# Linear attention rewritten feature-major, inside a four-stage fp32 kernel

### What does this kernel compute?

```python
q = silu(x @ Wq); k = silu(x @ Wk); v = x @ Wv       # 16 heads of 16 features
q = lrpe_rotate(q); k = lrpe_rotate(k)
# chunks of 128 tokens, S is the state carried from chunk to chunk (16 x 16 per head)
scores  = einsum('bthd,bshd->bhts', qi, ki) * D[None]
o_intra = einsum('bhts,bshd->bthd', scores, vi)
o_inter = einsum('bthd,bhde->bthe', qi * decay_q, S)
S_new   = lam_C * S + einsum('bshd,bshe->bhde', ki * decay_k, vi)
o = o_intra + o_inter
# gated RMS norm by head, then the output projection
x = o * sigmoid(x @ Wg1 @ Wg2)
x = x * rsqrt(mean(x * x, by head) + 1e-6) * norm_weight
return x @ Wo
```

### Which lines change?

The output of a chunk is now accumulated feature-major, features on partitions and tokens in columns. The queries are multiplied by their decay before the product with the state, and both products add up in PSUM. The values stand as the weights of the scores' product, padded with zeros to blocks of 32 columns, one for each head, and the scores of a head stream through them, into one of four groups of 32 partitions. The scores themselves are plain fp32 matmuls, one in place of three. The gate is made feature-major too. The mean squares by head are made with a matmul over a 0/1 matrix and spread back with another one, in two halves of four chunks. The output projection takes the outputs as they stand, with plain fp32 and the norm weight multiplied into the weights. The stage's first weights are split by ScalarE and VectorE in steps 25 to 28 of the expert stage before it, and not by ScalarE and GpSimd at its own beginning. The diff, cut:

```diff
# squared_relu_experts_phase, in the steps of ScalarE and of VectorE
+    LINEAR_AT = (25, 27)
+                    if isinstance(it, int) and n in LINEAR_AT:
+                        k = LINEAR_AT.index(n)
+                        act_e.wait_ge(net.raw_loaded, 16 * len(PIECES0) + 32)
+                        raw, hi, _ = linear_weights(net)
+                        nc.scalar.activation(hi[:, :, LINEAR_PIECES[k]], raw[:, :, LINEAR_PIECES[k]], ACT.Copy).then_inc(net.linear_high, 1)
+                    if isinstance(it, int) and n - 1 in LINEAR_AT:
...
+                        nc.vector.tensor_tensor(lo[:, :, cols], raw[:, :, cols], hi[:, :, cols].bitcast(F32),
+                                                ALU.subtract).then_inc(net.linear_split, 1)
# linear_attention_phase, GpSimd
-                for k, (hi, lo, raw) in enumerate(WEIGHTS):
-                    pool.wait_ge(w_high, k + 1)
-                    nc.gpsimd.tensor_tensor(lo, raw, hi.bitcast(F32), ALU.subtract).then_inc(w_split, 1)
+                nc.gpsimd.memset(v[:, :, :, :, :], 0.0).then_inc(zeroed, 1)
...
# TensorE: scores(n)
-                        last = product(nc, ps[:, SCORE_BANKS[r], c * 2 * P:(c + 1) * 2 * P], k_h[rows, n % 2, c, :],
-                                       k_l[rows, n % 2, c, :], qp_h[rows, n % 2, c, :, :].rearrange("p j t -> p (j t)"),
-                                       qp_l[rows, n % 2, c, :, :].rearrange("p j t -> p (j t)"), True, True)
+                    for c in range(DC):
+                        for r in range(PAIRS):
+                            rows = slice(32 * r, 32 * (r + 1))
+                            last = nc.tensor.matmul(ps[:, SCORE_BANKS[r], c * 2 * P:(c + 1) * 2 * P], k_t[rows, n % 2, c, :],
+                                                    q_p[rows, n % 2, c, :, :].rearrange("p j t -> p (j t)"), start=True, stop=True)
# TensorE: outputs(n)
-                    pe.wait_ge(v_done, n + 1)
+                    pe.wait_ge(v_done, min(n + 3, TT))
+                    pe.wait_ge(q_decayed, n + 1)
...
-                        nc.tensor.matmul(ps[:, 3, D + c * P:D + (c + 1) * P], q_t[:, n % 4, c, :], state[:, c, :],
-                                         start=True, stop=True)
+                        nc.tensor.matmul(O_FULL[:, c, :], state[:, c, :], q_s[:, n % 4, c, :], start=True, stop=False)
                     pe.wait_ge(sc_done, PAIRS * (n + 1))
-                    for h in range(H1):
-                        last = nc.tensor.matmul(ps[:, 4, h * HD:(h + 1) * HD], sc[:, n % 2, h, :],
-                                                v[:, n, h * HD:(h + 1) * HD], start=True, stop=True)
+                    for c in range(DC):
+                        for j in range(2):
+                            for r in range(PAIRS):
+                                k = PAIRS * c + r
+                                last = nc.tensor.matmul(O_FULL[32 * r:32 * (r + 1), c, :], v[:, n % 4, k, j, :], sc[:, n % 2, 2 * k + j, :],
+                                                        start=False, stop=j == 1)
                     last.then_inc(out_full, 1)
# TensorE: the order of a step, and the tail
-                    if n >= 2:
+                    if n > 2:
                         scores(n - 2)
...
+                    if n == 2:
+                        scores(0)
...
+                    if n == MS_AT:
+                        mean_squares(0)
+                pe.wait_ge(chain, ROOT)
+                spread(0)
+                mean_squares(1)
+                pe.wait_ge(act_done, TT)
+                pe.wait_ge(wo_done, DC)
+                output_projection(0)
+                pe.wait_ge(chain, 2 * ROOT)
+                spread(1)
+                output_projection(1)
# ScalarE: the copies of a step
-                        nc.scalar.activation(q_t[:, i % 4, :, :], q_ps, ACT.Copy)
                         for j in range(2):
-                            nc.scalar.activation(qp_h[:, i % 2, :, j, :], q_ps, ACT.Copy, scale=in_pair[:, j:j + 1])
+                            nc.scalar.activation(q_p[:, i % 2, :, j, :], q_ps, ACT.Copy, scale=in_pair[:, j:j + 1])
# VectorE: in the loop
-                    if group_at(n) is not None:
-                        norm_scale(group_at(n))
-                        for j in range(2):
-                            nc.vector.scalar_tensor_tensor(qp_l[:, i % 2, :, j, :], q_ps, in_pair[:, j:j + 1],
-                                                           qp_h[:, i % 2, :, j, :].bitcast(F32), ALU.mult, ALU.subtract)
-                        nc.vector.tensor_tensor(k_l[:, i % 2, :, :], ps[:, 2, D:].rearrange("p (c t) -> p c t", c=DC),
-                                                k_h[:, i % 2, :, :].bitcast(F32), ALU.subtract).then_inc(t_split, 1)
+                        nc.vector.tensor_tensor(q_s[:, i % 4, :, :], ps[:, 3, 0:D].rearrange("p (c t) -> p c t", c=DC),
+                                                decay_q[:, :, :], ALU.mult).then_inc(q_decayed, 1)
-                        nc.vector.tensor_tensor(o[:, i, :], inter[:, i % 2, :], ps[:, 4, 0:D], ALU.add).then_inc(o_done, 1)
+                        nc.vector.tensor_tensor(o[:, :, chunk(i)], O_FULL, gate[:, :, chunk(i)], ALU.mult).then_inc(o_done, 1)
...
+                    if n == MS_AT:
+                        inverse_rms(0)
+                scale(0)
+                scale(1)
+                inverse_rms(1)
...
```

More of the change, by code:

```diff
@@ L1086, in load_linear_weights, with linear_weights @@
 def load_linear_weights(sp, net):
-    sp.dma_start(net.raw[:, 0:DC * W1].rearrange("p (c n) -> p c n", c=DC), net.dram["w1a"]).then_inc(net.raw_loaded, 16)
+    sp.dma_start(linear_weights(net)[0], net.dram["w1a"]).then_inc(net.raw_loaded, 16)
     sp.dma_start(net.raw[:, DC * W1:RAW1].rearrange("p (c n) -> p c n", c=DC), net.dram["wo1"]).then_inc(net.raw_loaded, 16)
+def linear_weights(net):
+    return tuple(ap[:, 0:DC * W1].rearrange("p (c n) -> p c n", c=DC) for ap in (net.raw, net.shared1_h, net.shared1_l))
+LINEAR_PIECES = (slice(0, QK), slice(QK, W1))
 def linear_attention_phase(nc, net):
-    W = W1
     PAIRS = P // 32
+    HALF = TT // NB
     with ExitStack() as mem:
@@ L1104, in linear_attention_phase @@
         ps, xn_h, xn_l = net.ps, net.xn_h, net.xn_l
[L1105 to L1108, removed]
+        w_h, w_l = linear_weights(net)[1:]
+        wo = net.raw[:, DC * W1:RAW1].rearrange("p (c n) -> p c n", c=DC)
+        wo_w = sb("wo_w", [P, DC, D])
         wg2, weight = sb("wg2", [HD, D]), sb("weight", [P, DC])
@@ L1124, in linear_attention_phase @@
         state, kv = sb("state", [P, DC, P]), sb("kv", [P, DC, P])
-        inter = sb("inter", [P, 2, D])
-        o, gate, sq = sb("o", [P, TT, D]), sb("gate", [P, TT, D]), sb("sq", [P, TT, D])
+        gate, o, sq = sb("gate", [P, DC, T]), sb("o", [P, DC, T]), sb("sq", [P, DC, T])
         g1_t = sb("g1_t", [HD, T])
-        ms, rms, root = sb("ms", [P, TT, H1]), sb("rms", [P, TT, H1]), sb("root", [P, 2, TT * H1])
-        o_h, o_l = sb("o_h", [P, DC, T], F32R), sb("o_l", [P, DC, T], F32R)
+        rms, root = sb("rms", [P, NB, P]), sb("root", [P, 2, P])
@@ L1142, in linear_attention_phase @@
+        zeroed = sem("zeroed")
         y_full, y_added = sem("y_full"), sem("y_added")
-        norm = Norm(nc, net, "n2", mem, xc=sq[:, :, :])
+        norm = Norm(nc, net, "n2", mem, xc=o[:, :, :].rearrange("p c t -> p (c t)").rearrange("p (i d) -> p i d", d=D))
         SCORE_BANKS = [5, 6, 7, 4]
-        O_BANKS = [[5, 6], [7, 4]]
+        KV = ps[:, 2, 0:D]
+        O_FULL = ps[:, 1:3, D:D + P]
+        MS = ps[:, 2, D + P:BANK]
+        Y_BANKS = [0, 3, 1, 2]
         STEPS = TT + 2
-        GROUPS1 = TT // 2
@@ L1149, in linear_attention_phase, with chunk @@
[L1149 to L1154, removed]
+        G1 = slice(QK + D, W1)
+        MS_AT = HALF + 2
+        ROOT, CONSTS = 12, 192
         def heads(ap):
             return ap.rearrange("p (h e) -> p h e", e=HD)
[L1159 to L1163, removed]
+        def chunk(n):
+            return slice(n * P, (n + 1) * P)
@@ L1165, in of_pair, with values @@
         def of_pair(ap, r):
             return ap.rearrange("p (c r j) t -> p c r (j t)", c=DC, j=2)[:, :, r, :]
+        def values(n):
+            return v[:, n % 4, :, :, :].rearrange("p k j e -> p k (j e)").rearrange("p k (b e) -> p k b e", e=HD)[:, :, 0:4:3, :]
         with nc.Block() as block:
@@ L1229, in projections @@
                     for bank, cols in ((0, slice(0, QK)), (1, slice(QK, QK + D))):
+                        if bank and n > 2:
+                            pe.wait_ge(o_done, n - 2)
                         for c in range(DC):
-                            last = product(nc, ps[:, bank, 0:cols.stop - cols.start], xn_h[:, c, toks], xn_l[:, c, toks],
+                            last = product(nc, ps[:, bank, 0:cols.stop - cols.start], xn_h[:, c, chunk(n)], xn_l[:, c, chunk(n)],
```

(148 more changed lines are left out.)

138 lines of the change are left out of this document (29 added, 109 removed).

### Where does the old version spend its time?

How to read it: one execution, slowest core, us unless ns; L and a number is a source line. 1 busy time by engine, 2 the same in 40 slices (tenths; PEclk the granted TensorE clock), 3 DMA queues, 4 the chain that set the end, 5 groups by cost and what they waited for, 6 DMA issues and landing times. The chain is left out here.

```text
span 1255.0 us, 18150 instructions
## 1 busy us (share of the span) xinstructions
PE 1115.4 (89%) x6268; PEld 951.4 (76%) x6268; DVE 768.9 (61%) x1307; ACT 627.7 (50%) x1025; POOL 640.5 (51%) x420
## 2 busy tenths in 40 slices
PE   4799999999999999999958999679997866999991
PEld 3688888888888878888756766459986766999991
DVE  5577765776657766677657344547666434777760
ACT  2466653666446664566524233241213143888771
POOL 2365633755336543564321577422203578888884
PEclk9999999999999999999978999876656987999996
DMA  4000000000005990000020466130000275788773
GB/s 157 1 18 10 18 1 3 26 1 18 1 3 100 207 199 1 1 1 1 1 69 16 155 209 213 59 126 1 1 1 5 86 251 171 216 213 211 207 143 47
DMA packets 46506, 99.30 MB, mean 79 GB/s; under 512 B 13041, under 2 KB 28726, under 8 KB 44752
## 3 DMA queue, kind: packets, MB, share of 16 engines
q1 hardware_dynamic: 30016, 83.74, 22.7%
q0 software_dynamic: 16400, 14.39, 6.4%
HBM read 83.59 MB, written 37.17 MB: 96 GB/s over the span
## 5 line engine op out<-in xcount | busy, mean ns | idle before, releaser
L377 POOL TENSOR_TENSOR at_prob<-at_prob,at_inv_sum 128x1024 f32<-128x1024 f32 x128 | 242.4, 1896 | 305.6 <-DVE at_inv_sum L599 305.6
L642 DVE TENSOR_TENSOR at_pt_l<-ps,at_pt_h 128x512 fp32r<-128x512 f32 x256 | 176.6, 690 | 111.6 <-ACT at_pt_h L566 111.2
L566 ACT ACTIVATE at_pt_h<-ps 128x512 fp32r<-128x512 f32 x256 | 152.7, 598 | 137.9 <-PE ps L487 137.5
L536 ACT ACTIVATE at_prob<-ps,at_neg_max 128x1024 f32<-128x1024 f32 x128 | 143.0, 1117 | 36.2 <-DVE at_neg_max L634 31.0
L634 DVE TENSOR_REDUCE at_neg_max<-ps 128x1 f32<-128x1024 f32 x128 | 155.5, 1215 | 3.6 <-PE ps L40 3.3
L487 PE MATMUL ps<-ident,at_prob 128*128 128x128 f32 x1024 | 153.8, 272 | 1.4 <-POOL at_prob L377 1.0
L487 PEld LDWEIGHTS ps<-ident,at_prob 128*128 128x128 f32 x1024 | 126.6, 140 | 36.5 <-POOL at_prob L377 3.5
L38 PE MATMUL ps<-at_k_h,at_q_h 128*128 128x512 f32 x256 | 120.7, 471 | 3.5 <-ACT at_prob L536 3.5
L38 PE MATMUL ps<-at_pt_h,at_v_h 128*128 128x512 f32 x256 | 103.5, 404 | 4.9 <-DVE at_pt_l L642 4.9
L40 PE MATMUL ps<-at_k_h,at_q_l 128*128 128x512 f32 x256 | 100.8, 394 | 0.0
L40 PE MATMUL ps<-at_pt_h,at_v_l 128*128 128x512 f32 x256 | 100.7, 393 | 0.0
(11 more groups left out here) (297 smaller groups left out, 2774.6 us busy)
## 6 DMA issues: line engine op xcount, KB each, us to landing
e_raw<-in_we SPq DMA_DIRECT2D x32, 624.0 KB, 5.6
f_cw_row<-cw SPq DMA_DIRECT2D x32, 512.0 KB, 4.6
slots<-in_empty SPq DMA_DIRECT2D x4, 3468.0 KB, 59.8
f_x_raw<-slots SPq DMA_DIRECT2D x32, 433.5 KB, 4.1
f_e_raw<-in_we SPq DMA_DIRECT2D x32, 128.0 KB, 2.7
at_wq_raw<-in_wq SPq DMA_DIRECT2D x4, 512.0 KB, 3.3
at_wo_raw<-in_wo SPq DMA_DIRECT2D x4, 512.0 KB, 3.3
x<-in_x SPq DMA_DIRECT2D x2, 512.0 KB, 4.4
```

Of the source, the lines that this page charges most:

```text
L377: nc.gpsimd.tensor_tensor(prob[:, t % RING, :], prob[:, t % RING, :], inv_sum[:, t:t + 1].broadcast_to([P, T]), ALU.mult).then_inc(normed, 1)
L536: nc.scalar.activation(halves(prob[:, t % RING, :]), slot(k), ACT.Exp, bias=neg_max[:, t:t + 1], accum_out=row_sum[:, t:t + 1]).then_inc(e ...
L566: nc.scalar.activation(pt_h[:, e[1] % 2, :], turned(e[1]), ACT.Copy).then_inc(pt_high, 1)
L642: nc.vector.tensor_tensor(pt_l[:, e[1] % 2, :], turned(e[1]), pt_h[:, e[1] % 2, :].bitcast(F32), ALU.subtract).then_inc(pt_split, 1)
```

### What were the times without the change?

| what | before |
|---|---|
| time, median of 3 runs | 1252.76 us (1249.79 to 1254.29) |
| the profiled execution's own time | 1256.99 us |
| its span in the trace | 1255.0 us |
| TensorE busy | 1115.4 us (89%) |
| VectorE busy | 768.9 us (61%) |
| ScalarE busy | 627.7 us (50%) |
| GpSimd busy | 640.5 us (51%) |
| mean granted TensorE clock | 0.921 |

### What did the forecast say?

TensorE's order was taken to bound the linear attention loop, provided VectorE did not become the limit. Savings of 28 (loop) + 4 and 2 (opening) + 3 (tail) = 37 us gave 1216 us, between 1196 and 1239.

### Faster or slower?

| | before | after |
|---|---|---|
| time, median of 5 runs | 1253.83 us (1249.79 to 1258.41) | 1208.03 us (1206.26 to 1213.70) |
| the profiled execution's own time | 1256.99 us | 1213.70 us |
| its span | 1255.0 us | 1211.8 us |

What follows compares the result with a forecast made beforehand.

Steps and rivals of the forecast that it cites:

- TensorE's order set the loop: Linear attention loop: TensorE is never idle, so the change is worth what it takes off TensorE, unless VectorE becomes the limit.
- the loop: Eight chunks of linear attention: a chunk put at 8 us, 8 x 3.5 = 28 us saved.
- the opening: Start of the linear attention stage: 4 us saved by removing the stall behind GpSimd, 2 us by starting first scores earlier.
- the tail: From first output transposes to the next stage, 21 us: loses transposes and splits, gets fp32 products, 3 us saved.
- The 3.5 us a chunk: Linear attention loop: the saving claimed for each of eight chunks, 28 us in all.
- the column groups run side by side: Product of scores and values: if four groups run together, sixteen matmuls cost about 2 us at lower clock, 1 us at higher.
- VectorE's lighter load: Loop: VectorE loses low-part subtractions, normalisation and separate decay, falling from 10.0 us to about 6.5 us a chunk.
- Three small terms: Outside the loop: 4 us from the GpSimd stall, 2 us from earlier first scores, 3 us in the tail.
- taking the weight split off GpSimd: Stage opening: removes the stall where one small VectorE instruction took 3.29 us; 4 us saved.
- earlier scores: Stage opening: the first scores start without waiting for the gate; 2 us saved.
- The split in the stage before: Expert stage before linear attention: splitting the weights there uses idle time of ScalarE and VectorE.
- The opposite case: Loop: column and row groups run one after another, scores and values about 14 us a chunk, kernel 1290 us; slower 0.06.

### Why was the prediction right, and where it was off?

The forecast was 1216 us, 37 us faster; measured were 1208.0 us, 46 us faster. Direction and place were right: TensorE's order set the loop, and the change shortened it. The sum came near for a mixed reason: the loop gave more than forecast, the opening and the tail nothing.

The main cause is the product of scores and values. With the scores standing, sixteen 16-column matmuls took 35.4 us in eight chunks; with the values standing and the scores streaming into four column groups, 8.6 us. Undoing this one part in the changed kernel (and leaving out what would bring the two layouts together) brought the time from 1208.0 us to 1245.5 us and a chunk from 6.6 us to 10.5 us. In the kernel before, TensorE's loads of the standing scores were busy as long as the product itself, 35.4 us, for only 16 columns each:

```profile
L1273 PEld LDWEIGHTS ps<-la_v,la_sc 128*128 128x128 f32 x256 | 35.4, 225 | 0.2 <-DVE la_sc L1406 0.2
```

With that one part undone, VectorE's work in the loop stayed as light as in the change, 41.0 us against 41.6 us, so a lighter VectorE alone doesn't make the loop fast.

The term that was mis-sized is the loop, put at 8 us a chunk, 28 us for eight chunks; a chunk took 6.61 us, seven periods saved 35.2 us and the last outputs 4.1 us. The 3.5 us a chunk of that sum don't follow from its parts: 2.4 us for the product (4.4 to 2 us) and 0.7 us for the scores make 3.1 us at the lower clock, and 4.1 us with the product at the higher. And it left the untouched matmuls as long as they had been, at a granted clock of about 0.65. The clock was 1.00 throughout the changed loop. With the scores standing again and nothing else changed, it was 0.79 in the loop: in one chunk 1.00 in the 16-column matmuls, 0.50 in most of the projections behind them, and 1.00 again after. The untouched projections took 3.64 us in that chunk in place of 2.22 us. So of the 4.0 us by which that chunk is longer (10.5 against 6.5 us), 2.6 us are the product itself (3.64 to 1.08 us) and 1.4 us lie in projections at another clock. No run changed the clock alone; that it follows from the order of the work is as far as the runs go.

That the column groups run side by side was assumed, since no row before showed it: "about 2 us at the lower clock and 1 us at the higher". It was 1.08 us, at the higher. The Trainium skill, TensorEngine Tiling (Array Packing), section Key Properties, says that different tiles can load weights and multiply in parallel; the trace agrees, with sixteen 128-column fp32 matmuls in 1.08 us where two that use the whole array take 0.61 us.

The forecast let the parts add up. They don't. On the kernel before, streaming alone gave 14 us, plain scores alone nothing (1256.2 us against 1254.8 us), both together 16 us. TensorE finished earlier and then waited for VectorE: 19.8 us of the loop for the keys' low parts, or, with plain scores, 13.3 us for the outputs, which share a PSUM bank with the last scores and stand behind the normalisation in VectorE's queue. With both, moving the normalisation behind the loop took a chunk from 9.59 us to 7.77 us, while the clock in the loop rose from 0.82 to 0.91. In the changed kernel, letting the last scores wait for the outputs as before cost 0.59 us a chunk. From 7.77 to 6.61 us, that leaves 0.57 us that were not taken apart. The forecast saw VectorE's lighter load (6.5 us forecast, 5.9 us measured), but only as a bound; with the old load in its queue, TensorE's saving did not come through.

Three small terms were wrong. The opening was to save 4 us by taking the weight split off GpSimd, and 2 us by earlier scores; from the stage's start to the first product with the state it took 34.5 us against 34.0 us. The old stall did go, and although zeroing the padded values now held a VectorE instruction for 1.73 us, the first matmuls with weights started 2.6 us earlier. But they ran at the lower clock: the first twelve started 0.43 us apart, 0.23 us before, and that took 2.3 us back. From them to the gate's matmuls it took another 1.4 us more: ScalarE's table load came behind the next projections (827.43 us) and not beside them. The first scores still wait for the gate; they only stand behind a projection and the transposes, and from the gate's first matmul on this saved 0.4 us, not 2. The split in the stage before did cost nothing there, as forecast: that stage's TensorE steps stayed 3.1 us apart.

The tail, from TensorE's first instruction behind the last outputs to the next stage, was to save 3 us and took 21.1 us as before. In it TensorE waited 4.85 us for a VectorE instruction that stood while GpSimd worked, and behind that wait the second half of the output projection ran at a clock of 0.56 and took 6.57 us, where the first half took 3.72 us. No run shows what the tail takes without it.

The opposite case, the groups running one after another and the kernel at 1290 us, did not come about.

### What carries over to other kernels?

Let the wide operand stream and the narrow one stand: a matmul of few columns pays for loading a whole block of weights, and narrow outputs can go side by side into column groups. When TensorE's share of a loop falls, look at once for what its next instruction waits for: the place of the normalisation in VectorE's queue and a shared PSUM bank were worth 1.8 and 0.6 of the 5.0 us a chunk that the loop gained here. And price untouched matmuls at both clocks, since a change in the order of the work can move the clock for all of them, as it did here.

### What did the runs show of the hardware?

The granted clock did not follow TensorE's busy share. In the loop before, busy 80.4 of 81.5 us, it was 0.68; in the loop after, busy 37.6 of 46.3 us in the records, 1.00. Four kernels with a part of the change have loops of 0.79 to 0.91 with busy shares from 72% to 93%, and the two at these ends (53.6 of 74.5 us; 68.5 of 73.6 us) have the same clock, 0.79. Where 16-column matmuls were put back into the changed kernel, TensorE was busy without a gap from them into the projections, and the clock fell from 1.00 to 0.50.

A VectorE instruction can stand for as long as one of GpSimd lasts. In the tail after the change one reciprocal-root step of 0.29 us took 4.35 us, from 0.04 us after GpSimd began to split the next stage's weights with an instruction of 4.24 us; TensorE waited 4.85 us for the result. The Trainium skill, SBUF — State Buffer, section Summary: rules for kernel authors, has the rule: a VectorE instruction with two SBUF inputs fully blocks behind a GpSimd one that reads SBUF, and this row agrees. At the stage's opening a small VectorE instruction with one input stood 1.73 us during a GpSimd fill that reads nothing. The two inputs of that rule don't cover this; the rule has a second case, VectorE in its 2-port mode, and no row shows whether that held here. No run moved either piece of work.
